# Scan stage of a Mamba and mixture-of-experts kernel: sums of squares on ScalarE in place of VectorE statistics, residuals of the rows on TensorE, one-hot from PSUM, slots written by their sum

**Trace summary.** One profiled execution on the slowest core, in us unless ns is written; L12 is line 12 of the kernel. 1 busy time (PEld: TensorE's weight loads), 2 busy tenths in 40 slices (PEclk: granted clock), 3 DMA queues, 4 the chain that ended last, 5 costly groups with the idle time before them and its releaser, 6 DMA issues. The chain is left out here.

```text
span 1795.1 us, 27271 instructions
## 1 busy us (share of the span) xinstructions
PE 1447.6 (81%) x6976; PEld 830.4 (46%) x6976; DVE 1541.7 (86%) x2440; ACT 1015.6 (57%) x1864; POOL 1216.3 (68%) x1042
## 2 busy tenths in 40 slices
PE   3688888788878977878878787765099999999966
PEld 1333333333333333333433333322099999999922
DVE  3799999999999999999999999997377777777746
ACT  2765664755656656566475564643176666666611
POOL 2155587777877877778777787787667666767700
PEclk9698998898998999899899899898599999999989
DMA  6112132222322222222223231221433444444378
GB/s 71 54 71 88 58 105 78 87 104 75 105 81 101 84 87 94 86 96 86 96 80 110 75 105 69 88 90 51 139 105 117 117 116 118 119 118 119 105 265 274
DMA packets 139304, 183.51 MB, mean 102 GB/s; under 512 B 47683, under 2 KB 113999, under 8 KB 130966
## 3 DMA queue, kind: packets, MB, share of 16 engines
q1 hardware_dynamic: 108054, 133.75, 23.8%
q0 software_dynamic: 21504, 42.26, 7.0%
q10 hardware_dynamic: 9600, 5.79, 1.1%
HBM read 127.21 MB, written 56.60 MB: 102 GB/s over the span
## 5 line engine op out<-in xcount | busy, mean ns | idle before, releaser
L722 POOL TENSOR_TENSOR hc<-hs_wd,cs_bd 128x1024 f32<-128x1024 f32 x256 | 612.8, 2394 | 196.0 <-DVE hs_wd L893 181.4
L893 DVE TENSOR_TENSOR_SCAN hs_wd<-dA,pD 128x1024 f32<-128x1024 f32 x256 | 584.8, 2284 | 7.3
L1233 PE MATMUL pY<-hc,ident 128*128 128x512 f32 x1024 | 547.3, 656 | 4.2 <-POOL hc L722 3.4
L1456 POOL DMA_INDIRECT expert_out<-yo,xr x288 | 284.1, 987 | 131.9 <-issue 103.9
L882 DVE TENSOR_TENSOR pD<-du,pB 128x1024 f32<-128x1024 f32 x256 | 313.2, 1224 | 21.0 <-DVE hs_wd L893 2.3
L1233 PEld LDWEIGHTS pY<-hc,ident 128*128 128x128 f32 x1024 | 209.6, 209 | 201.5 <-issue 185.0
L566 ACT ACTIVATE dA<-delta,a_neg 128x512 f32<-128x512 f32 x256 | 182.9, 714 | 193.0 <-DVE hs_wd L893 100.4
L772 POOL DMA_INDIRECT expert_rows<-rows,slu x224 | 229.5, 1024 | 79.2 <-POOL rows L764 34.6
L1224 PE MATMUL pB<-bcs,sel 96*128 96x512 bf16 x256 | 106.2, 416 | 184.7 <-DVE pD L882 184.4
L1517 DVE TENSOR_SCALAR ut<-pU,bu 128x256 f32<-128x256 f32 x288 | 126.3, 479 | 112.9 <-PE pU L1585 112.2
L569 ACT ACTIVATE dA<-delta,a_neg 128x511 f32<-128x511 f32 x256 | 180.9, 706 | 0.0
(11 more groups left out here) (207 smaller groups left out, 1957.5 us busy)
## 6 DMA issues: line engine op xcount, KB each, us to landing
cs_bd<-c_rows SPq DMA_DIRECT2D x64, 1024.0 KB, 4.6
xr<-expert_rows SPq DMA_DIRECT2D x144, 194.0 KB
yk<-expert_out SPq DMA_DIRECT2D x16, 1024.0 KB, 8.2
expert_out<-yo,xr POOLq DMA_INDIRECT x288
xa<-in_L_attn_x_dram SPq DMA_DIRECT2D x16, 256.0 KB, 2.8
xb<-in_L_attn_x_dram SPq DMA_DIRECT2D x16, 256.0 KB, 3.2
x_mid<-x1s SPq DMA_DIRECT2D x16, 256.0 KB, 2.4
xm<-x_mid SPq DMA_DIRECT2D x16, 256.0 KB, 5.7
```

The lines of the kernel that those rows point to most:

```text
L722: nc.gpsimd.tensor_tensor(hc[:, n % RING].rearrange("p (h l) -> p h l", h=HALF), hs[:, n % RING].rearrange("p (h l) -> p h l", h=HALF), cs ...
L893: nc.vector.tensor_tensor_scan(hs[:, n % RING], dA[:, n % RING], pD[:], 0.0, ALU.mult, ALU.add).then_inc(S["h_done"], 1)
L1233: last = mm(pY[:, h * L:(h + 1) * L], ident[:], hc[:, n % RING, h * L:(h + 1) * L], start=(n == 0), stop=(n == NS - 1))
L1456: nc.gpsimd.indirect_dma_start(yk_d, bass.IndirectOffsetOnAxis(ap=ids[:, u, sx, ID:ID + 1], axis=0), yo[:, u % 4, sx, :], None, bounds_che ...
```

**Old kernel.**

| what | value |
|---|---|
| time, median of 3 runs | 1800.61 us (1799.57 to 1800.70) |
| the profiled execution: its time, its span | 1796.95 us, 1795.1 us |
| busy over the span | PE 81%, DVE 86%, ACT 57%, POOL 68% |
| 123 to 1200 us, the 16 batches: busy | PE 876.28, DVE 1037.60, ACT 631.64, POOL 817.66 us |
| L882 `drive`, L893 `scan` (DVE), mean | 1.22 us, 2.28 us |
| L934 second residual (DVE), mean | 0.68 us |
| L998 slots converted, L999 weights (DVE), mean | 0.26 us, 0.16 us |
| L1246 fp32 identity product of 512 columns (PE), 13 batches | 13.3 us, 26 instructions |
| L1224 bf16 product of 512 columns (PE), mean | 0.41 us |
| ACT_TABLE_LOAD (ACT), 2 in a batch, mean | 1.28 us |

**Task.**

```python
x = x + layernorm(mamba(layernorm(x)))          # x: (16, 512, 128)
x = x + layernorm(moe(layernorm(x)))

# mamba: layer norm, projection, causal convolution, then the scan
h = dA * h + dBu;  y = sum_n h * C              # 256 channels x 16 states, over 512 steps
return y * silu(res) @ out_proj_w + residual

# moe, the part that the scan stage prepares
logits = x @ router_weight.T + router_bias
top_v, top_i = top_k(logits, 4)
probs = softmax(top_v)
```

**Patch.** The variances of the output projection and of the middle activation are taken by ScalarE as sums of squares (`Square` with an accumulated output), the mean of the second from the input's statistics, since the mean of the projection's output is zero by its weights. The two residuals are made on TensorE in PSUM as differences (identity times `xn`, less the parts), and ScalarE converts them; in the last batch they stay on VectorE. The index of the one-hot compare lies in PSUM. The sum over the one-hot writes the slots as uint32 itself, and the weights are multiplied on GpSimd. The order of the slots moves with it.

```diff
-            def post_rstd(b, ready, v, l, r, done, k):
+            def post_rstd(b, ss, l, r, done, k):
+                act.wait_ge(S["post_act"], POST_ACT * b + k)
+                nc.scalar.activation(l[:], ss[:], ACT.Ln, bias=eps_col[:], scale=1.0 / DM
...
+            def post_o(b):
+                act.wait_ge(S["op_ps"], b + 1)
+                for j in range(JT):
+                    last = nc.scalar.activation(sq[:, j], pQ[:, j * DM:(j + 1) * DM], ACT.Square,
+                                                accum_out=ss2[:, j:j + 1])
+                last.then_inc(S["post_act"], 1)
+                post_rstd(b, ss2, lnv2, rr2, S["or_ready"], 1)
+            def post_x(b):
+                act.wait_ge(S["x1_ready"], b + 1)
+                for j in range(JT):
+                    last = nc.scalar.activation(sq[:, j], x1s[:, j], ACT.Square, scale=-1.0,
+                                                bias=mv[:, b % 4, j, 0:1],
+                                                accum_out=ss3[:, j:j + 1])
+                last.then_inc(S["post_act"], 1)
+                post_rstd(b, ss3, lnv3, rr3, S["xr_ready"], 3)
...
+                    act.wait_ge(S["rest_ps"], b + 1)
+                    nc.scalar.activation(
+                        rows[:, p, :, DM:2 * DM], pP[:].rearrange("p (j c) -> p j c", j=JT),
+                        ACT.Copy).then_inc(S["rmid_ready"], 1)
+            def post_lo(b, p):
+                act.wait_ge(S["low_ps"], b + 1)
+                nc.scalar.activation(
+                    rows[:, p, :, 2 * DM:3 * DM], pP[:].rearrange("p (j c) -> p j c", j=JT),
+                    ACT.Copy).then_inc(S["rows_ready"], 1)
...
             def post(b, p, slot):
-                if slot == 6:
-                    post_rstd(b, S["ov_ready"], mv2, lnv2, rr2, S["or_ready"], 1)
+                if slot == 5:
+                    post_o(b)
                 elif slot == 8:
-                    post_rstd(b, S["xv_ready"], mv3, lnv3, rr3, S["xr_ready"], 2)
+                    post_x(b)
...
+                elif slot == 13:
+                    post_mid(b, p)
                 elif slot == 14:
-                    post_exp(b)
-                    post_mid(b, p)
+                    post_exp(b, p)
+                elif slot == 15 and not late(b, 1):
+                    post_lo(b, p)
...
-                    nc.gpsimd.tensor_copy(words[:, :, WEIGHT].bitcast(F32), wts[:, p, :, k]
-                                          ).then_inc(S["meta"], 1)
+                    nc.gpsimd.tensor_tensor(words[:, :, WEIGHT].bitcast(F32), ex[:, p, :, k],
+                                            rc[:, p], ALU.mult).then_inc(S["meta"], 1)
...
-            def post_o(b):
-                dve.wait_ge(S["op_ps"], b + 1)
-                stats(pQ[:].rearrange("p (j c) -> p j c", j=JT), st2, S["post"], b * POST)
-                aggregate(mv2, st2, S["ov_ready"])
...
-                stats(x1s, st3, S["post"], b * POST + 4)
-                aggregate(mv3, st3, S["xv_ready"])
...
+        topf = pQ[:, 3 * JT * NE:3 * JT * NE + JT * TOPK].rearrange("p (j k) -> p j k", j=JT)
...
-                nc.vector.tensor_reduce(slf[:], hp[:].rearrange("p j k e -> p (j k) e"), AX.X,
-                                        ALU.add).then_inc(S["post"], 1)
...
-                nc.vector.tensor_copy(slu[:, p], slf[:]).then_inc(S["slots_ready"], 1)
-                nc.vector.tensor_tensor(
-                    wts[:, p], ex[:],
-                    rc[:].rearrange("p (j o) -> p j o", o=1).to_broadcast([P, JT, TOPK]),
-                    ALU.mult).then_inc(S["wts_ready"], 1)
+                    nc.vector.tensor_reduce(slu[:, p], hp[:].rearrange("p j k e -> p (j k) e"),
+                                            AX.X, ALU.add).then_inc(S["slots_ready"], 1)
...
             def light(b, p, n):
                 if not early(b, 1):
-                    if n == 5:
-                        post_o(b - 1)
-                    elif n == 7:
+                    if n == 7:
                         post_x1(b - 1, 1 - p)
                     elif n == 13:
                         post_top(b - 1)
+                        post_hot(b - 1)
                     elif n == 15:
-                        post_sum(b - 1)
+                        post_sum(b - 1, 1 - p)
...
-                    elif n == 13:
-                        post_hot(b - 1)
-                        post_rest(b - 1, 1 - p)
-                    elif n == 15:
-                        post_slots(b - 1, 1 - p)
-                        post_lo(b - 1, 1 - p)
...
+            def subtract_parts(b, p, parts):
+                mm(pP[:], ident[:], xn[:].rearrange("p j c -> p (j c)"), start=True, stop=False)
+                for part in range(parts):
+                    last = mm(pP[:].rearrange("p (j c) -> p j c", j=JT), negb[:],
+                              rows[:, p, :, part * DM:(part + 1) * DM], start=False,
+                              stop=(part == parts - 1))
+                return last
+            def post_rest(b, p):
+                pe.wait_ge(S["rhi_ready"], b + 1)
+                pe.wait_ge(S["z_ready"], 2 * min(b + 3, NB))
+                subtract_parts(b, p, 1).then_inc(S["rest_ps"], 1)
+            def post_low(b, p):
+                pe.wait_ge(S["rmid_ready"], b + 1)
+                subtract_parts(b, p, 2).then_inc(S["low_ps"], 1)
...
+                elif post and slot == 12 and not late(b - 1, 1):
+                    post_rest(b - 1, 1 - p)
                 elif post and slot == 14:
                     post_rank(b - 1)
+                    if not late(b - 1, 1):
+                        post_low(b - 1, 1 - p)
```

More of the change, by code:

```diff
@@ L66, in build @@
             tri=sb("tri", [P, P], BF16), onesb=sb("onesb", [P, P], BF16),
+            negb=sb("negb", [P, P], BF16),
             less=sb("less", [96, 2, 96], BF16), rep3=sb("rep3", [2 * NS, 3, 2 * NS]),
@@ L97, in setup_phase @@
         ow_sum, ow_done = sb("ow_sum", [P, HALF]), sem("ow_done")
-        made, w_in, a_exp, sel_made = (sem(n) for n in ("made", "w_in", "a_exp", "sel_made"))
+        made, w_in, a_exp, sel_made, neg_made = (
+            sem(n) for n in ("made", "w_in", "a_exp", "sel_made", "neg_made"))
         NW = 17
@@ L151, in _ @@
             nc.gpsimd.memset(keep["eps2_col"][:], EPS * EPS)
-            less = keep["less"]
+            less, negb = keep["less"], keep["negb"]
+            nc.gpsimd.memset(negb[:], 0.0).then_inc(neg_made, 1)
             nc.gpsimd.memset(less[:], 0.0).then_inc(sel_made, 1)
@@ L169, in _ @@
                     ins.then_inc(sel_made, 1)
+            pool.wait_ge(neg_made, 1)
+            nc.gpsimd.affine_select(out=negb[:], in_=negb[:], compare_op=ALU.not_equal, fill=-1.0,
+                                    base=0, pattern=[[-1, P]], channel_multiplier=1)
         @block.vector
@@ L236, in mamba_phase @@
                               "cb", "dtb", "dg", "rtw", "rtb"))
-        sel, tri, onesb, eps_col, one_col, eps2_col, less, rep3 = (
+        sel, tri, onesb, eps_col, one_col, eps2_col, less, rep3, negb = (
             keep[n] for n in ("sel", "tri", "onesb", "eps_col", "one_col", "eps2_col", "less",
-                                      "rep3"))
-        mv = sb("mv", [P, 2, JT, 2])
+                              "rep3", "negb"))
+        mv = sb("mv", [P, 4, JT, 2])
         rr1 = sb("rr1", [P, 2, 2, JT])
@@ L271, in mamba_phase @@
         xk = sb("xk", [P, JT, DM])
[L272 to L275, removed]
+        ss2, lnv2, rr2 = sb("ss2", [P, JT]), sb("lnv2", [P, JT]), sb("rr2", [P, JT])
+        ss3, lnv3, rr3 = sb("ss3", [P, JT]), sb("lnv3", [P, JT]), sb("rr3", [P, JT])
+        sq = sb("sq", [P, JT, DM])
         m3 = sb("m3", [P, JT])
@@ L279, in mamba_phase @@
         xnT = sb("xnT", [P, L])
-        rest = sb("rest", [P, JT, DM])
+        rest = zt[:, 0:JT * DM].rearrange("p (j c) -> p j c", j=JT)
         lg = sb("lg", [P, JT, NE])
@@ L338, in mamba_phase @@
             b_ps da_ready c_out c_in0 c_in1 dbu_ready h_done hc_ready hc_used
-            skip_ready post y3_ready op_ps ov_ready or_ready xv_ready xr_ready
-            m3_ready xn_ready xnT_ps xnT_ready rhi_ready rr_ready rmid_ready rows_ready lg_ps lg_done
+            skip_ready post y3_ready op_ps or_ready xr_ready
+            m3_ready xn_ready xnT_ps xnT_ready rhi_ready rest_ps rr_ready rmid_ready low_ps rows_ready lg_ps lg_done
             m_ready ex_ready rk_ps rk_done slots_ready post_act sc_done meta
-            passed shift shift3 wts_ready top_ready nm_ready
+            passed shift shift3 rc_ready top_ready nm_ready
             end_ready t_made t_link pad_made padded b3_out bd_in copied wide_done sc_last""".split()
@@ L345, in mamba_phase @@
         block = ctx.enter_context(nc.Block())
-        PRE, POST, META = 4, 16, 9
-        POST_ACT = 2
+        PRE, POST, META = 4, 6, 9
+        POST_ACT = 4
         def schedule(eng, batch):
@@ L491, in post_xn @@
                 if not early(b, 1):
```

(71 more changed lines are left out.)

26 lines of the change are left out of this document (10 added, 16 removed).

**Estimate beforehand.** VectorE sets the scan stage's pace until TensorE becomes the limit; 6.4 us per batch removed, 96 us over 15 batches, counted at 70 to 80% (68 to 77 us), gives 1728 us, between 1703 and 1760.

**Effect.** Change in run time: -3.1%.

The changed kernel takes 1743.95 us (median of four runs, 1740.22 to 1748.97) against 1800.09 us: a ratio of 0.9687 with a 95% interval of 0.9670 to 0.9704, so 56 us less. The profiled execution has a span of 1742.9 us against 1795.1.

The account below looks back on a forecast made before the run.

Parts of the forecast that it names:

- The sum of 6.4 us taken from VectorE per batch: Scan stage: residuals, two tiles' statistics, slot conversion, weights product and compare time removed from VectorE; 96 us over 15 batches.
- the residual's 2.00: VectorE, scan stage: removing the first residual was counted as saving 2.00 us per batch.
- the compare's 1.25: VectorE's one-hot compare: 1.25 us on average, expected to take 0.41 with its index in PSUM, 0.8 less.
- ScalarE gains about 4.5 us and keeps room: Scan stage: ScalarE, busy 44.24 of a 73.0 us batch, takes about 4.5 us more and still has room.
- the loss put on TensorE's load: Statistics leave VectorE where TensorE is already full (9.60 of 9.60); part of that gain becomes waiting for TensorE.
- 20 to 30% off: Scan stage: only 70 to 80% of the sum counted, 4.5 to 5.1 us per batch, 68 to 77 us.
- TensorE's 65.1 us per batch against 66.6: Scan stage after the change: TensorE at 65.1 us per batch against 66.6 given as VectorE's.
- TensorE's added products, 3.3 us per batch: Two fp32 and three bf16 products, falling in slots 12 and 14 where TensorE had idle time (7.13 busy of 12.00).
- The slower side: Late ScalarE, two more table loads, statistics waits inside every batch: 7 us against 6.4 saved, about 1810 us; slower chance 0.04.
- The tail: After the last batch: gains at most a few us, since its residuals stay on VectorE.

**Why the prediction was right in direction and range, and 16 us too low.**

The forecast was 1728 us (1703 to 1760); measured were 1743.95 against 1800.09.

**The main cause: work taken off the engine that bounds the scan stage.** The kernel is 56 us faster because VectorE, which was busy for 70.16 of a batch's 73.0 us, has less to do: from the first to the sixteenth `y` (the product that closes a batch) its busy time fell from 1045.87 to 972.50 us. Where nothing else disturbs it, a batch of the changed kernel takes 67.5 to 68.1 us. The strongest test is the changed kernel with one square of four on ScalarE: its VectorE issues the same instructions, its batches take 66.7 to 67.6 us, and it took 1707.57 us in all (with three squares left out this is a bound, and not a kernel to use). The parts were also put back one by one: with the statistics back on VectorE the kernel took 1767.22 us, with the residuals back 1783.98 us. So they are worth 23 and 40 us in this kernel, with the waiting that comes and goes with them.

**The sum of 6.4 us taken from VectorE per batch was nearly right.** Fourteen batches took 73.3 us on average before and 67.3 with one square of four, which is 6.0. But it mixed two kinds of time. About 2.1 us of it (1.3 of the residual's 2.00, 0.8 of the compare's 1.25) was not VectorE's work but waiting for GpSimd: put back, the residual took 0.70 us on average. In these traces a VectorE instruction with two inputs in SBUF that meets GpSimd's multiply of the states by C (under way, or recorded as starting up to 0.7 us later) ends 0.3 to 1.1 us after it, and the compare with its index in PSUM keeps its 0.42 us while the multiply runs. The Trainium skill, "SBUF — State Buffer", section "SBUF: two separate sides", says that VectorE with two SBUF inputs and GpSimd reading SBUF take a shared port pair as an exclusive lock, and the second blocks. The traces agree: before the change the first residual took 0.68 us alone and 2.7 to 3.0 when it met the multiply. Only the order differs in part, as a multiply recorded as starting up to 0.7 us after the VectorE instruction still went first. Removing such an instruction can hand the wait to the next one of its kind. `delta` and `du`, the two products of 128x1024 that prepare the next batch, together took 0.98 us per batch more than before, so half of the 2.1 came back. With the compare's index moved to PSUM alone, in the kernel before, the residual's mean rose from 2.00 to 2.59 us. Yet that kernel took 1789.82 us against 1801.30, 7 to 15 us less by the interval, which is more than the 0.24 us per batch that these two rows leave; the rest is not explained.

**The step that failed: "ScalarE gains about 4.5 us and keeps room", with the loss put on TensorE's load.** The forecast took 20 to 30% off for waits where TensorE was already full, near the removed statistics. Measured was a loss of 42% (56 of 96 us were kept), and elsewhere. It also held TensorE's 65.1 us per batch against 66.6 as VectorE's; 66.6 was the length of a batch that it expected, and VectorE's busy time by the same sum is 63.8. TensorE came near neither: over fourteen batches it was busy for 59.4 us in each (60.0 before), at a mean granted clock of 0.97 for 0.91. By its total ScalarE had room (628 us busy of 1087 before, 678 of 1033 after, so 3.3 us per batch more for the 4.5 of the forecast), but four of its squares stand in slot 8 between silu and the copies of the B and C rows, for which TensorE waits: 0.39 us each and 0.19 for each read of the accumulator, 1.7 us for the four by their starts. TensorE then waited for the copy, 24.8 us in fourteen batches, 1.77 us each; with one square it was 0.61, and with none, before the change, zero. The groups of the changed kernel, 160 to 1120 us:

```profile
L595 ACT ACTIVATE sq<-x1s,mv 128x128 f32<-128x128 f32 x56 | 21.6, 386 | 0.0
L595 ACT ACTIVATION_READ_ACCUMULATOR sq<-x1s,mv 128x1 f32 x56 | 10.5, 188 | 0.0
L1227 PE MATMUL pQ<-bcf,rep 32*96 32x512 f32 x56 | 31.3, 638 | 24.8 <-ACT bcs L541 24.8
```

That wait alone was borne: the seven short batches have it too. Where a stretch of 3.4 us at half the clock (6.8 in one batch) fell on slots 10 to 12 as well, in seven of fourteen batches, the row of B came 1.1 to 2.8 us late, and in six of these `delta` or `du` then met GpSimd's multiply for 2.0 to 2.8 us more. With three of the four squares left out, waits for the row of B (`pB`) and for the logits and the long `delta` and `du` vanished but for 0.4 us: they had been 33.9 us, and the time fell by 36.4.

TensorE's added products, 3.3 us per batch in the forecast, were rightly placed where it had time. With most of them left out the kernel took 1744.80 us, no change.

What stays open is how much of the loss the clock alone makes. The squares alone, at the full clock, make little of it: the seven short batches take 67.5 to 68.1 us with them, for 66.7 to 67.6 with one square. In the changed kernel and the two others that keep the four squares in slot 8 (the residuals back on VectorE; most of the residual products left out) there are 25 batches with the half-clock stretch in slots 10 and 11, and all of them wait 0.8 to 2.8 us for the row of B; of the 17 without it one waits, for 0.5 us. But the stretch stands at this place in none of the batches of the kernels without the four squares there, so no row shows what it would cost without the squares.

**The slower side did not come.** It was to come from squares that make ScalarE late and force two more table loads, and from waits for the statistics' chain. ScalarE loads its tables 14 times for silu and 14 times back in the stretch of fourteen batches, as before; the squares forced none. What came of a late ScalarE are the waits above, 1.1 to 2.8 us for the row of B in seven of the batches, and not 7 us in every one. The tail was expected to gain at most a few us and gained none (558.3 to 558.8).

**What to carry to other kernels.**

Read an instruction's minimum beside its mean: where a two-input VectorE instruction shows two sizes and the larger ends just after a GpSimd one, the difference is waiting, and it can move to the next such instruction unless an input lies in PSUM or the two are kept apart in time.

Before moving work to an engine "with room", look at what stands behind it in that engine's own order. Three squares, some 1.2 us by their starts, ahead of a copy that TensorE needs cost this kernel 36 us of a possible 92. With all four squares moved behind the copies, and the second normalisation and GpSimd's shift moved with them, it took 1771.26 us, 27 us more than the changed kernel: the waits for the row of B were gone, but VectorE waited 31.6 us for the logits in thirteen batches.

Look at batches one by one. A mean of 69.7 us hid batches of 67.8, one of 69.8 and others of 71 to 73, and only their difference showed the cause.

**What the runs showed of the hardware that was not expected.**

TensorE's busy time in the scan stage fell although it got 46.6 us of new products (32.0 of fp32, 14.6 of bf16). From the first to the sixteenth `y` it was busy for 881.96 us at a mean granted clock of 0.91 before and for 874.77 us at 0.97 after (the columns are the length, the busy us of PE, PEld, DVE, ACT and POOL, the granted clock and DMA):

```profile
150.00:1237.00 1087.00, 881.96 (x2493) 383.74 (x2491) 1045.87 (x1312) 628.37 (x1112) 831.14 (x648) 0.91 0.25 87
151.00:1184.00 1033.00, 874.77 (x2598) 386.27 (x2596) 972.50 (x1011) 678.11 (x1369) 834.40 (x651) 0.97 0.26 92
```

The sum of states (L1247, L1233 before) took 612 ns on average over the whole run, for 656. The kernel before was at 1.2 GHz around slots 14 to 1 for 3.4 to 13.7 us in every batch, after a stretch in which TensorE, in the one batch that was read for it, had been busy for 7.13 of 12.00 us; the new products stand in that stretch, and after the change what is left there are single stretches of 3.4 us in half of the batches. With the residuals back on VectorE, and so with none of the new products, stretches of up to 10.2 us returned there, and TensorE was busy for 872.76 us from the first to the sixteenth `y`, at 0.93. With light products of 11.3 us in their place it was busy for 857.71 us, at 0.96. The Trainium skill, "TensorE: Matmul & The Clock Gate", section "Part 1: The HAM clock gate (the "warmup" mystery)", says that the throttled clock is the default and that activity releases it; the traces agree as far as more work in an idle stretch went with a mean clock of 0.97 for 0.91. Against the kernel with none of them, 46.6 us of products thus came with only 2.0 us more of busy time. That the clock made the whole difference is not shown, as the slots of VectorE and ScalarE differ too.
